# A routed layer's slot table moved from DRAM scatters to TensorE sums, with filling matmuls around a recurrence

**Profile.** How to read it: one execution, slowest core, us unless ns; L and a number is a source line. 1 busy time by engine, 2 the same in 40 slices (tenths; PEclk the granted TensorE clock), 3 DMA queues, 4 the chain that set the end, 5 groups by cost and what they waited for, 6 DMA issues and landing times.

```text
span 2301.5 us, 33718 instructions
## 1 busy us (share of the span) xinstructions
PE 1752.2 (76%) x11807; PEld 1293.2 (56%) x11807; DVE 1038.2 (45%) x2915; ACT 718.4 (31%) x2332; POOL 608.0 (26%) x711
## 2 busy tenths in 40 slices
PE   6999999996568998543137777236888888988988
PEld 4777777774455555332125554123567676766866
DVE  2455546554422222644401111335577767766532
ACT  2433333332232222211012222011344344433454
POOL 1222222221000000276666666311021111221110
PEclk9999999997678999676568898655898999999999
DMA  4000000001020000203047777420000000000001
GB/s 188 6 6 1 6 6 6 1 1 38 28 93 1 2 2 2 74 10 92 1 78 204 190 207 191 115 106 16 10 12 17 10 17 9 8 8 3 3 1 36
DMA packets 83311, 103.86 MB, mean 45 GB/s; under 512 B 25824, under 2 KB 71776, under 8 KB 82400
## 3 DMA queue, kind: packets, MB, share of 16 engines
q1 hardware_dynamic: 66320, 84.44, 11.4%
q0 software_dynamic: 16864, 17.71, 4.3%
HBM read 84.56 MB, written 17.76 MB: 44 GB/s over the span
## 4 chain that ended last, share of the span: by engine, by line
PE 54%; DVE 15%; issue 9%; DMA 9%; POOL 7%; ACT 5%; SPq 0%; POOLq 0%; ACTq 0%; DVEq 0%
PE bank L522 4%; PE bank L1095 4%; DMA routed_sum<-space,scatter_rows 4%; POOL slot_table L1531 3%; PE bank L1090 3%; DMA space<-normalised_rows,gather_rows 3%; PE bank L2128 3%; PE bank L515 3%; PE bank L2035 2%; PE bank L2081 2%; PE bank L530 2%; PE bank L630 2%; PE bank L2090 1%; PE bank L604 1%; PE bank L1066 1%
## 5 line engine op out<-in xcount | busy, mean ns | idle before, releaser
L1531 POOL DMA_INDIRECT slot_table<-space x128 | 133.0, 1039 | 90.1 <-issue 39.2
L2333 POOL TENSOR_TENSOR space<-space 128x512 f32<-128x512 f32 x64 | 66.6, 1040 | 325.0 <-DVE space L2599 325.0
L2259 ACT ACTIVATE space<-space 128x128 f32<-128x128 f32 x256 | 99.3, 390 | 113.9 <-DVE space L2595 113.9
L782 POOL TENSOR_TENSOR space<-space 128x512 f32<-128x512 f32 x64 | 66.2, 1040 | 228.4 <-DVE space L885 228.2
L702 ACT ACTIVATE space<-bank,space 128x128 f32<-128x128 f32 x256 | 90.2, 380 | 93.4 <-DVE space L879 93.4
L1584 POOL DMA_INDIRECT routed_sum<-space,scatter_rows x64 | 102.7, 1605 | 44.6 <-POOL scatter_rows L1578 14.0
L1436 PE MATMUL bank<-ident,space 128*128 128x128 f32 x132 | 26.4, 302 | 101.7 <-DMA space<-normalised_rows,gather_rows 101.6
L1226 DVE TENSOR_TENSOR space<-space 128x16 f32<-128x16 f32 x254 | 37.1, 175 | 146.8 <-ACT space L1167 146.8
L1090 PEld LDWEIGHTS bank<-space,w_even 128*64 128x64 f32 x2048 | 70.0, 137 | 55.9 <-DVE space L1226 55.2
L1095 PE MATMUL bank<-zrow 128*128 128x512 bf16 x369 | 101.0, 383 | 0.0
L1715 DVE TENSOR_TENSOR space<-space,bank 128x192 f32<-128x192 f32 x64 | 22.7, 355 | 164.8 <-ACT space L1504 164.8
(11 more groups left out here) (389 smaller groups left out, 4357.3 us busy)
## 6 DMA issues: line engine op xcount, KB each, us to landing
space<-in_w_gate_up SPq DMA_DIRECT2D x32, 768.0 KB, 4.7
space<-in_w_down SPq DMA_DIRECT2D x32, 256.0 KB, 5.1
ctxT<-in_ctxT SPq DMA_DIRECT2D x24, 256.0 KB, 2.8
w_even<-in_w_mqa SPq DMA_DIRECT2D x1, 5380.0 KB, 16.9
routed_sum<-zrow SPq DMA_DIRECT2D x2, 2176.0 KB, 11.6
space<-in_w_down SPq DMA_DIRECT2D x32, 128.0 KB, 5.5
space<-routed_sum SPq DMA_DIRECT2D x16, 256.0 KB, 3.5
w_odd<-in_w_spike SPq DMA_DIRECT2D x1, 3253.0 KB, 18.9
```

What stands on the lines that cost most here:

```text
L1531: pool.indirect_dma_start(table[:, :], bass.IndirectOffsetOnAxis(ap=slot[lane][:, b, k:k + 1], axis=0), rows_w[lane][:, b, k, :], None).th ...
L2259: last = nc.scalar.activation(prob4[:, t % 4, j, :], masked[:, t % 2, j, :], ACT.Exp, bias=sm4[:, 0, t % 4, j:j + 1], accum_out=sm4[:, 1, ...
```

**Old kernel.**

| | us |
|---|---|
| median of 3 runs (2287.07 to 2301.08) | 2293.84 |
| profiled execution: its own time | 2303.53 |
| profiled execution: span | 2301.5 |
| TensorE busy in the span | 1752.2 (76%) |
| VectorE busy | 1038.2 (45%) |
| ScalarE busy | 718.4 (31%) |
| GpSimd busy | 608.0 (26%) |

**Task.**

```python
# block 1, recurrence: 128 steps; gate, drive and the state feed each other
# block 1, routed feed-forward, E=64 experts, K=8, capacity C=128, T=2048 tokens
probs = softmax(x @ router_w.T)
topk_w, topk_ids = top_k(probs, K);  topk_w /= sum(topk_w)
onehot = topk_ids.reshape(-1)[:, None] == arange(E)
pos = cumsum(onehot, 0)[arange(T * K), flat_e] - 1
valid = pos < C
x_buf[flat_e * C + pos] = x[tok]              # only where valid
h = silu(xb @ w_gate) * (xb @ w_up)           # per expert
y = h @ w_down
routed = segment_sum(y[slot] * flat_w * valid, tok)
return routed + shared_expert(x)
# block 2, feed-forward: w -> clip(round(w * scale), -1, 1) / scale, scale = 1 / mean|w|
```

**Change tried.** The slot table becomes a 128 x 64 array in on-chip memory, one for tokens and one for weights; the steps of VectorE that masked and summed the weights (`ew`, `wk`) and its wait for `slots_free` are dropped. For each of the eight choices a one-hot matrix of the place in the expert (`at_slot`, VectorE) is multiplied on TensorE with the choice's expert row times token and weight (`chosen`, GpSimd), and VectorE adds the sum to `slots`. The scatters, the table in DRAM and its read are gone. GpSimd's expert loop is unrolled and takes indices straight from `idx_all`, without copies. Quantising block 2's weights moves into the front part, one matrix after another; the loads of two weight sets (`mlstm`, `low`) move ahead of the recurrence's input stage. Fills are added in that input stage, and eight in front of the loop.

```diff
 # front part: attn_pe / attn_dve, woven at Q8_AT = 24, 44, 64 us of the plan
+        def quantise(n):                       # attn_pe
+            yield 3.4
+            pe.wait_ge(*seen_by("quant", n)[2]("sum"))
+            nc.tensor.matmul(SPX[:, 0:1], ones[:], wsum[:, n:n + 1], start=True, stop=True).then_inc(*own_signals("quant", 0)("sum"))
+        def quantise(n):                       # attn_dve
...
+            dve.wait_ge(w_loaded["bit"], n * 16 + 16)
+            V.tensor_reduce(wsum[:, col], wtmp[:], AX.X, ALU.add, apply_absolute_value=True).then_inc(*done("sum"))
...
+            V.tensor_scalar(wtmp[:], wtmp[:], wsc[:, col], ROUND, ALU.mult, ALU.add).then_inc(*done("r"))
...
+            V.tensor_scalar(wq_b[NB_W[n]], wtmp[:], -1.0, None, ALU.max).then_inc(*done("q"))
 # rec_sp
         front_done(sp)
+        for name in ("mlstm", "low"):
+            load_weights(sp, name)
 # rec_pe
+        def fill(n, bk):
+            for _ in range(n):
+                nc.tensor.matmul(bk[:, 0:512], zrow_b[:, 0:P], zrow_b[:, 0:512], start=True, stop=True)
...
                 yield from turn_x(st, i, lane, bk[0])
+                fill(3, bk[1])
...
                     last.then_inc(*done(what))
+                    fill(3, bk[0])
                     yield
...
                 last.then_inc(*done("drive"))
+                fill(3, bk[0])
...
+        for _ in range(8):
+            keep_busy(bank[4])
         pe.wait_ge(act_s.sem, act_s.all("rec_in"))
 # moe_pe, end of a chunk
+                pe.wait_ge(*POOL("aw1"))
+                pe.wait_ge(*DVE("B1"))
+                for b in range(BC):
+                    for k in range(TOPK):
+                        last = nc.tensor.matmul(bk[3][:, 0:2 * NE], at_slot[lane][:, b, k, :], chosen[lane][:, b, k, :],
+                                                start=b == 0 and k == 0, stop=b == BC - 1 and k == TOPK - 1)
 # moe_pool, chunks
-                for b in range(BC):
-                    for k in range(TOPK):
-                        pool.indirect_dma_start(table[:, :], bass.IndirectOffsetOnAxis(ap=slot[lane][:, b, k:k + 1], axis=0),
-                                                rows_w[lane][:, b, k, :], None).then_inc(scattered, 16)
-                pool.wait_ge(scattered, (2 * i + lane + 1) * (16 * BC * TOPK))
-                pool.sem_inc(slots_free, 1)
+                for b in range(BC):
+                    pool.wait_ge(*DVE(f"eq{b}"))
...
+                    nc.gpsimd.tensor_tensor(chosen[lane][:, b, :, 0:NE], same[lane][b][:], over(lg1[lane][:, b, :], TOPK), ALU.mult).then_inc(*done(f"at{b}"))
+                    nc.gpsimd.tensor_tensor(chosen[lane][:, b, :, NE:2 * NE], same[lane][b][:], over(gates1[lane][:, b, :], TOPK), ALU.mult).then_inc(*done(f"aw{b}"))
 # moe_pool, expert loop
-            for u in range(2):
-                nc.gpsimd.tensor_copy(gidx[:, 2 * par + u:2 * par + u + 1], idx_all[:, bass.ds(2 * pair + u, 1)]).then_inc(gidx_set, 1)
-            pool.wait_ge(gidx_set, 2 * pair + 2)
-                                        bass.IndirectOffsetOnAxis(ap=gidx[:, 2 * par + u:2 * par + u + 1], axis=0)).then_inc(gathered[par][u], 16)
+                                        bass.IndirectOffsetOnAxis(ap=idx_all[:, 2 * pair + u:2 * pair + u + 1], axis=0)).then_inc(gathered[par][u], 16)
 # moe_dve, chunks
+                    nc.vector.tensor_tensor(same[lane][b][:], over(key[lane][:, b, :], TOPK), wide(mk[lane][:, b, :], NE), ALU.is_equal).then_inc(*done(f"eq{b}"))
+                    nc.vector.tensor_tensor(at_slot[lane][:, b], over(C("turned"), TOPK), wide(place_f[lane][:, b, :], P), ALU.is_equal).then_inc(*done(f"B{b}"))
...
+                dve.wait_ge(*PE("tab"))
+                nc.vector.tensor_tensor(slots[:].rearrange("p c e -> p (c e)"), bk[3][:, 0:2 * NE], slots[:].rearrange("p c e -> p (c e)"),
+                                        ALU.add).then_inc(*done("tab"))
-        quantise_dve()
-        dve.wait_ge(table_read, 16)
```

More of the change, by code:

```diff
@@ L315, in own @@
         return tuple(Steps(sem(f"{name}_{engine}_steps")) for engine in ("tensor", "scalar", "vector", "gpsimd"))
-    STREAMS = {st: own(st) for st in ("proj", "attn", "mixed", "spike", "mlstm", "bit", "head", "mqa", "end")}
+    STREAMS = {st: own(st) for st in ("proj", "attn", "mixed", "spike", "quant", "mlstm", "bit", "head", "mqa", "end")}
     def stream(st, pe, act, dve, pool):
@@ L429, in block_program @@
            pool=["b", "e0", "e1", "c0", "c1", "drstd", "rstd"])
-    FRONT = ("proj", "attn", "mixed", "spike")
+    ROUND = 1.5 * 2.0 ** 23
+    KI = INNER // P
+    NB_W = ("wg", "wu", "wd")
+    QAT = 20648
+    wq_b = {n: area(f"q_{n}", [P, KD * INNER], QAT + k * 1024, BF16) for k, n in enumerate(NB_W)}
+    wtmp = area("wtmp", [P, KD * INNER], QAT + 3072)
+    wsum = area("wsum", [P, 3], QAT + 5120)
+    wsc = area("wsc", [P, 3], QAT + 5123)
+    winv = area("winv", [P, 3], QAT + 5126)
+    half_g, half_gu = area("half_g", [P, 1], QAT + 5129), area("half_gu", [P, 1], QAT + 5130)
+    id_b = area("id_b", [P, P], QAT + 5136, BF16)
+    stream("quant", pe=["sum"], act=[], dve=["sum", "mean", "sc", "inv", "r", "s", "q"], pool=[])
+    Q8_AT = [(24.0, 1.0), (44.0, 1.0), (64.0, 1.0)]
+    FRONT = ("proj", "attn", "mixed", "spike", "quant")
     front_stats = {"proj": (bnst[0], mv[0], veps[0]), "mixed": (bnst[1], mv[1], veps[1]), "spike": (bnst4, mv4, veps4)}
@@ L436, in block_program, with matrices, front_chunks @@
     K_AT = [at + TA + 12.0 for at in A_AT]
-    def front_chunks(a, j, m, k):
+    def matrices(work):
+        for n in range(len(NB_W)):
+            yield from timed(work(n), *Q8_AT[n])
+    def front_chunks(a, j, m, k, q=nothing):
         ones_at = [(at, 1.0) for at in A_AT]
-        woven(chunks(m, ones_at), chunks(k, [(at, 1.0) for at in K_AT]), chunks(a, ones_at), chunks(j, ones_at))
+        woven(chunks(m, ones_at), matrices(q), chunks(k, [(at, 1.0) for at in K_AT]), chunks(a, ones_at), chunks(j, ones_at))
     def front_done(eng):
-        for st in FRONT:
+        for st in FRONT[:-1]:
             for s in STREAMS[st]:
@@ L481, in attn_sp, with load_matrix @@
         load_weights(sp, "spike")
+        def load_matrix(n):
+            if n:
+                sp.wait_ge(*seen_by("quant", n - 1)[2]("q"))
+            sp.dma_start(wtmp[:], ins["w_bit"][:, n * KD * INNER:(n + 1) * KD * INNER]).then_inc(w_loaded["bit"], 16)
+        load_matrix(0)
         for c in range(1, NCH):
@@ L485, in attn_sp @@
             sp.dma_start(ctxT[c % 2][:], ctxT_dram[:, :, c * TOK:(c + 1) * TOK]).then_inc(ctxT_loaded[c % 2], 16)
+            if c < len(NB_W):
+                load_matrix(c)
     def attn_pe():
@@ L995, in spiking @@
             yield from row_stats("spike", c, 61.5, 65.8)
-        front_chunks(attend, project, mixed, spiking)
+        def quantise(n):
+            PE, ACTS, DVE, POOL = seen_by("quant", n)
+            done = own_signals("quant", 2)
+            col = slice(n, n + 1)
+            yield 0.0
+            if n == 0:
+                V.tensor_copy(id_b[:], ident[:])
+            dve.wait_ge(w_loaded["bit"], n * 16 + 16)
+            V.tensor_reduce(wsum[:, col], wtmp[:], AX.X, ALU.add, apply_absolute_value=True).then_inc(*done("sum"))
+            yield 4.6
+            dve.wait_ge(*PE("sum"))
+            V.tensor_scalar(wsum[:, col], SPX[:, 0:1], 1.0 / (D * INNER), 1e-5, ALU.mult, ALU.max).then_inc(*done("mean"))
+            dve.wait_ge(*DVE("mean"))
+            V.reciprocal(wsc[:, col], wsum[:, col]).then_inc(*done("sc"))
+            dve.wait_ge(*DVE("sc"))
+            V.reciprocal(winv[:, col], wsc[:, col]).then_inc(*done("inv"))
+            yield 6.0
+            V.tensor_scalar(wtmp[:], wtmp[:], wsc[:, col], ROUND, ALU.mult, ALU.add).then_inc(*done("r"))
+            yield 8.5
+            dve.wait_ge(*DVE("r"))
+            V.tensor_scalar(wtmp[:], wtmp[:], ROUND, 1.0, ALU.subtract, ALU.min).then_inc(*done("s"))
+            yield 11.0
+            dve.wait_ge(*DVE("s"))
+            V.tensor_scalar(wq_b[NB_W[n]], wtmp[:], -1.0, None, ALU.max).then_inc(*done("q"))
+        front_chunks(attend, project, mixed, spiking, quantise)
     RW = weights["rec"]
@@ L1264, in block_program @@
     key = [area(f"key{n}", [P, BC, NE], M0 + 768 + n * MOE_LANE) for n in range(2)]
-    same = [area(f"same{n}", [P, TOPK, NE], M0 + 896 + n * MOE_LANE) for n in range(2)]
+    same = [[area(f"same{n}{b}", [P, TOPK, NE], at) for b, at in enumerate(places)]
+            for n, places in enumerate(((EX0 + 2048, EX0 + 2560), (M0 + 896, M0 + 896 + MOE_LANE)))]
     pickb = [area(f"pickb{n}", [P, BC, NE], M0 + 1408 + n * MOE_LANE, BF16) for n in range(2)]
-    weight = [area(f"weight{n}", [P, BC, TOPK], EX0 + 3200 + 16 * n) for n in range(2)]
     seen = area("seen", [P, NE], M0 + 1472, BF16)
@@ L1272, in block_program @@
     mk = [area(f"mk{n}", [P, BC, TOPK], M0 + 1526 + n * MOE_LANE) for n in range(2)]
```

(110 more changed lines are left out.)

98 lines of the change are left out of this document (20 added, 78 removed).

**Estimate beforehand.** The prediction took GpSimd's single scatters into the DRAM table to set the routed layer's time, and GpSimd to issue back to back in the expert loop. It summed 65 + 22 + 4 - 6 - 4 = 81 us gained: 2213 us, range 2165 to 2255.

**After the run.** Faster: a run takes 3.1% less time than it did.

The changed kernel takes 2225.91 us (median of four runs, 2219.63 to 2232.8) against 2297.46 us of the kernel before (four runs too, one more than stood behind the 2293.84 us above): a ratio of 0.9688 with a 95% interval of 0.9629 to 0.9748. It is faster by 71.5 us. The profiled execution took 2219.63 us with a span of 2217.8 us. TensorE is busy for 1775.1 us of it (80%), VectorE 1049.0 (47%), ScalarE 718.0 (32%) and GpSimd 516.2 (23%, 608.0 before).

The account below looks back on a forecast made before the run.

Parts of the forecast that it names:

- The chunks: Routed layer: without GpSimd's scatters a pair takes 38 us, the stage some 160 us instead of 223 plus table read; 65 us gained.
- the table's matmuls: Routed chunks: TensorE gets 32 added matmuls of 128 columns per pair, 5 to 12 us.
- The wait of 17 us: Routed chunks: in one pair of 45.4 us, VectorE only waits for the table during 17.24 us.
- GpSimd's products for the table: Routed chunks: eight GpSimd products per pair, at about 1.04 us, run beside VectorE.
- 22 us expected from taking out the index copies: Expert loop: removing two index copies frees about 1.8 us a pair; 0.7 us counted, 22 us in all.
- the gain per pair would be held below what GpSimd saves: Expert loop: the wait for the previous scatter to land shows again, leaving 0.7 of about 1.8 us a pair.
- The quantiser in the front part: Front part: quantising weights adds about 20 us of VectorE under a nearly full TensorE; 6 us lost.
- Two weight loads ahead of the recurrence: Recurrence: two weight loads stand ahead of its first context load; 4 us lost.
- Filling matmuls in the input stage: Recurrence's input stage: fills raise the clock but delay the other lane's matmuls; 4 us gained.

**Why the prediction held in its sum and where its steps missed.**

The kernel became 71.5 us faster by its medians, mainly because the routed chunks no longer wait for GpSimd's single scatters into a table in DRAM and for the table's read. That stage shrank from 229.5 to 156.6 us. With the table in DRAM put back into the changed kernel (its scatters, the wait for them, its read, and VectorE's steps for it) the stage took 220.0 us and the kernel 2287.0 us, a ratio of 0.9976 (0.9948 to 1.0004) to the kernel before. The expert loop gave 18.9 us more, because it was unrolled; the front part and the recurrence's input and output stages lost 13.1 together.

- **The chunks.** The prediction took GpSimd's scatters and the idle time ahead of them as the length of the stage and counted 38 us for a pair of chunks without them, 65 us of gain. Right in mechanism, and 72.9 us in the profile. The four pairs took 43.7, 36.9, 35.5 and, with the index, 40.5 us, 39.2 in the mean; the table's matmuls stand on the path of a pair with 7.2 us, inside the 5 to 12 assumed. The wait of 17 us that the prediction showed in one pair is only a part of what went: 59.5 us of the gain lie behind the transposes of the fourth pair, where GpSimd was still scattering until 1167.6 and the read of the table took another 6.4. Of the 72.9 us the table itself is 63.4, as its return showed. Of the other 9.5 some 5 can be read in the trace of before: the quantiser has left the stage, and beside its 128x2048 `tensor_scalar` on VectorE four scatters had taken 2.1 to 2.3 us instead of 0.96. The remaining 4.5 us stay open. During the 6.66 us of three `tensor_reduce` ahead of them the scatters kept 0.96 us. The Trainium skill ("SBUF — State Buffer", Who interferes with whom) states that a `tensor_scalar` in a two-port mode locks GpSimd out of the port pair that it needs to write DMA descriptors and that a `tensor_reduce` never does; both agree with these rows. That the `tensor_scalar` ran in such a mode is inferred.
- **GpSimd's products for the table: expected to run beside VectorE at about 1.04 us.** This missed for some of them. In the second, third and fourth pair the first product took 7.29 us, in the second from 1021.84 until VectorE had ended its comparisons at 1028.0 and begun copies out of PSUM (where matmul results land); the next seven of these pairs took 1.1 to 1.3 us. It cost nothing, since TensorE came to the table's matmuls only at 1035.4.
- **The expert loop: 22 us expected from taking out the index copies.** The sum was near (18.9 us in the profile), the step was wrong, and that the sum came near is luck. Not the copies stood in the way, but the rolled loop around them. With the copies back in the unrolled loop the stage took 274.7 us and the kernel 2222.9 us, a ratio of 0.9711 (0.9668 to 0.9754); with the rolled loop it took 288.8 us and 2241.6 us, 0.9795 (0.9779 to 0.9812). The wait behind a copy is 0.86 us rolled and 0.27 us unrolled. The prediction read the wait of 0.9 us as the price of a copy; most of it was the price of the rolled loop, whose copies take their column from a loop register. That it is the register, and not another part of the rolled code, is inferred. That the gain per pair would be held below what GpSimd saves was right (0.6 us in the mean), but not for the reason given, the wait for the previous scatter to land: from 1140 to 1380 us of the changed kernel GpSimd's scatters waited 58.2 us for ScalarE's rows and 1.4 us for a scatter to land.
- **The quantiser in the front part: 6 us of loss expected.** About right: 9.0 us in the profile of the changed kernel, and 5.6 to 7.7 in the profiles of four variants of it that have the same front part. Nearly all of it is lost in the first 94 us, where the three matrices are quantised: the first transposes of the small mixture start at 85.2 us before and at 93.8 us after. No run took the quantiser alone out of the front part again.
- **Two weight loads ahead of the recurrence: 4 us of loss expected.** Somewhat over-sized. The first pair of the input stage went from 32.7 us (609.62 to 642.36) to 37.3 (618.59 to 655.91), but only to 35.4 without the added fills. So 2.6 us came with the loads, while VectorE's wait for the first context load grew from 3.3 to 6.1 us, and 1.9 with the fills. No run took the loads alone away.
- **Filling matmuls in the input stage: 4 us of gain expected.** Missed. They lift the granted clock from 0.72 to 0.88, so that TensorE runs longer at the higher of its two levels, and the stage's three large groups of matmuls take 72.3 us instead of 82.8, but the fills themselves take 25.9 us of TensorE. The three later pairs became 2.6 us shorter by them, the first 1.9 us longer. Without the added fills the kernel took 2221.5 us, 0.9703 (0.9656 to 0.9750), so they change nothing that can be measured.

So the forecast of 2213 us was 13 us too low, within its range of 2165 to 2255. By the profile the stages differ by 83.7 us, near the 81 predicted, and this too is partly luck: the chunks gave 8 us more than their term and the input and output stages lost 4 where the fills and the loads should have cancelled; 4.9 us lie behind the experts, where no gain was forecast and the kernel without the added fills shows none. By the medians it is 71.5 us, and the spread of single runs (22 us before, 13 after) is as large as what is left over.

**What to carry to other kernels.**

A wait behind an instruction is not yet that instruction's price: before removing it, look whether the same instruction waits as long in unrolled code. A wait inside one step of a pipeline is not the measure of its chain either: here most of the gain lay behind the last pair, where the slow engine was still at work. Filling matmuls that raise the clock need not pay for themselves: here they raised it from 0.72 to 0.88 and left the stage as long as it was, probably because a chain over three engines sets it and TensorE had idle time in it. When many small scatters leave an engine, look at what ran beside them as well: part of the gain may belong to the neighbour that moved, here about 5 us of 72.9.

**What the runs showed of the hardware.**

A GpSimd `tensor_tensor` of 128x512 that takes 1.04 us elsewhere in this kernel took 7.29 us while VectorE ran comparisons with two operands in SBUF (the on-chip memory) back to back: it did not get in between them. The same 7.29 us stand in three of the four pairs; in the first pair no product took more than 2.24 us. The Trainium skill ("SBUF — State Buffer", Who interferes with whom) says that a VectorE instruction with two SBUF inputs contends with a GpSimd instruction that reads SBUF; the trace agrees, and shows the wait to last over a whole row of such instructions.

GpSimd's indirect scatters of 0.96 us slowed down beside two kinds of VectorE instructions: to 2.1 to 2.3 us beside `tensor_scalar` of 128x2048, and to 2.5 to 3.3 us, five times in two traces, beside rows of 128x512 `tensor_tensor` with two SBUF inputs.

In the front part a GpSimd product took 2.00 us instead of 1.04 beside the quantiser, and TensorE's transposes waited 2.60 us for it:

```profile
73.31 1.04 POOL L813 TENSOR_TENSOR space<-space 128x512 f32<-128x512 f32 x1 [7.66 <-DVE space L916]
75.49 1.23 DVE L1048 TENSOR_SCALAR space<-space 128x2048 f32<-128x2048 f32 x1
75.62 2.00 POOL L813 TENSOR_TENSOR space<-space 128x512 f32<-128x512 f32 x1 [1.27 <-DVE space L916]
```

This product stands on the path of the attention's normalised weights. How much of the 9.0 us of the front part such delays make up, against the load of VectorE itself, was not tried.
